# Where a step's store and reload of x are issued: between the high and the low transposes of a tile

**Profiler page.** One profiled execution on the slowest core, in us unless ns is written; L12 is line 12 of the kernel. 1 busy time (PEld: TensorE's weight loads), 2 busy tenths in 40 slices (PEclk: granted clock), 3 DMA queues, 4 the chain that ended last, 5 costly groups with the idle time before them and its releaser, 6 DMA issues. The chain is left out here.

```text
span 445.1 us, 9244 instructions
## 1 busy us (share of the span) xinstructions
PE 431.7 (97%) x3772; PEld 388.7 (87%) x3772; DVE 411.6 (92%) x420; ACT 405.9 (91%) x327; POOL 269.7 (61%) x163
## 2 busy tenths in 40 slices
PE   6999999899999999999999999999999999999995
PEld 5888898789999999999999999999999999988884
DVE  4999999999999999999999899999999999999761
ACT  3959989999999999999999999999999999999930
POOL 0000131457777777777777577677776666699860
PEclk9999999999999999999999999999999999999999
DMA  7993789999999999999999999999999999999995
GB/s 239 400 419 130 130 263 299 295 275 286 263 280 264 249 283 271 289 304 270 280 304 275 277 263 258 290 271 277 267 277 285 284 287 275 288 195 198 205 190 138
DMA packets 166650, 117.84 MB, mean 265 GB/s; under 512 B 149840, under 2 KB 162512, under 8 KB 162512
## 3 DMA queue, kind: packets, MB, share of 16 engines
q1 hardware_dynamic: 166064, 117.26, 99.6%
q10 hardware_dynamic: 544, 0.00, 0.1%
HBM read 75.83 MB, written 4.19 MB: 180 GB/s over the span
## 5 line engine op out<-in xcount | busy, mean ns | idle before, releaser
L343 POOL TENSOR_SCALAR dsum<-den,sigma 128x1 f32<-128x1 f32 x32 | 58.7, 1835 | 132.2 <-ACT e L452 132.2
L587 DVE CUSTOM_DVE_ANT_0 e<-mask,nd_row 128x4096 f32<-128x4096 bf16 x30 | 132.7, 4422 | 0.1
L846 PE MATMUL ps<-h_hi,eT 128*128 128x256 f16 x568 | 125.7, 273 | 2.6 <-DMA eT<-rows 2.1
L847 PE MATMUL ps<-h_lo,eT 128*128 128x256 f16 x568 | 125.7, 272 | 0.0
L864 PE MATMUL ps<-h_hi,eT 128*128 128x256 f16 x456 | 124.3, 273 | 0.0
L866 PE MATMUL ps<-h_hi,eT 128*128 128x256 f16 x456 | 124.3, 273 | 0.0
L865 PE MATMUL ps<-h_lo,eT 128*128 128x256 f16 x456 | 124.3, 273 | 0.0
L358 POOL TENSOR_TENSOR rstd<-veps,powers 128x1 f32<-128x1 f32 x32 | 115.3, 3602 | 10.9 <-DVE veps L634 10.6
L452 ACT ACTIVATE e<-e,ebias 128x4096 f32<-128x4096 f32 x32 | 118.8, 3714 | 2.5
L444 ACT ACTIVATE e<-e,s_col 128x4096 f32<-128x4096 f32 x32 | 118.4, 3702 | 0.0
L614 DVE TENSOR_TENSOR rows<-e,rows 128x2048 f16<-128x2048 f32 (+1 forms) x32 | 72.4, 2262 | 1.3 <-ACT rows L470 1.1
(11 more groups left out here) (79 smaller groups left out, 439.3 us busy)
## 6 DMA issues: line engine op xcount, KB each, us to landing
e<-in_adj_dram SPq DMA_DIRECT2D x32, 2048.0 KB, 8.8
eT<-in_x_dram SPq DMA_DIRECT2D x8, 512.0 KB, 8.7
out_dram<-o_sb SPq DMA_DIRECT2D x32, 128.0 KB, 7.8
xr<-in_x_dram SPq DMA_DIRECT2D x24, 128.0 KB, 8.4
eT<-rows SPq DMA_TRANSPOSE x64, 4.9
early<-in_x_dram SPq DMA_DIRECT2D x1, 1024.0 KB, 10.3
early<-in_L_gnn_W_dram SPq DMA_DIRECT2D x1, 256.0 KB, 3.1
ident<-in_identity_dram SPq DMA_DIRECT2D x1, 64.0 KB, 2.9
```

The costliest lines, as they stand in the source:

```text
L587: nc.vector.tensor_tensor_reduce(out=e32[:, t % NS, :], in0=mask[:], in1=nd_row[:], scale=1.0, scalar=3e38, op0=ALU.add, op1=ALU.min, accu ...
L846: nc.tensor.matmul(sums, hiT[:, j, :], h_hi[:, j, :], start=(j == 0), stop=False)
L847: nc.tensor.matmul(sums, hiT[:, j, :], h_lo[:, j, :], start=False, stop=False)
```

**Timings so far.**

| what | value |
|---|---|
| median of 3 runs | 448.56 us (446.95 to 448.88) |
| profiled execution, its own time | 446.85 us |
| profiled execution, its span | 445.1 us |
| granted TensorE clock, mean | 0.998 |
| TensorE matmul busy | 431.7 us (97%) |
| VectorE busy | 411.6 us (92%) |
| ScalarE busy | 405.9 us (91%) |
| GpSimd busy | 269.7 us (61%) |
| the one large DMA queue, share of 16 engines' span | 99.6% |
| bytes moved | 117.84 MB, mean 265 GB/s |
| median time to landing: `adj` load, store, reload of x, transpose | 8.8, 7.8, 8.4, 4.9 us |
| VectorE's last wait, for the last product | 1.2 us |

**Task.**

```python
h = x @ W.T
src = h @ a1
dst = h @ a2
e = leaky_relu(src[:, None] + dst[None, :], negative_slope=0.2)
e = where(adj == 0, -9e15, e)
attention = softmax(e, axis=1)
return layernorm(x + attention @ h)          # over the features, eps 1e-5
```

**Change tried.** In each step from 5 on, the store of the tile five back is issued right behind the high transpose, and, in each step from 2 on, the reload of x behind it; only then come the low transpose and the load. Before, the reload stood ahead of the high transpose and the store behind the load, except in the last steps, where a store and a reload already stood between the two transposes (`t >= NT - 2`), with the store one place later than after the change.

```diff
@@ -306,11 +306,10 @@
             for t in range(NT):
-                if 2 <= t < NT - 2:
-                    load_x(t)
                 turn_hi(t)
-                if t >= NT - 2:
-                    store(t - 6)
+                if t >= 5:
+                    store(t - 5)
+                if t >= 2:
                     load_x(t)
                 turn_lo(t)
                 if t < NT - NS:
                     load(t + NS)
                 if t == 1:
                     sp.wait_ge(h_ready, NP)
                     sp.dma_start(x_kept, x_v[:, KEPT.start:KEPT.stop:KEPT.step, :]).then_inc(x_kept_in, 16)
-                if 5 <= t < NT - 3 or t == NT - 1:
-                    store(t - 5)
             for t in range(NT - 5, NT):
                 store(t)
```

**Estimate beforehand.** The prediction took TensorE to bound the kernel, with almost no idle spots left. It summed 0 from the middle and 0 from the end to 448.4 us, range 446.4 to 451.0.

**After the run.** Run time went up by 1.0%.

The change made the kernel slower by about 1%: 451.97 us median (448.61 to 454.96, 18 runs) against 447.69 us (446.79 to 449.27, 18 runs) for the kernel before, a ratio of 1.0103 with a 95% interval of 1.0082 to 1.0123. The times also spread more, over 6.4 us where the kernel before spreads over 2.5 us.

What follows compares the result with a forecast made beforehand.

Steps and rivals of the forecast that it cites:

- TensorE bounds the kernel: Between 200 and 300 us TensorE's matmuls fill 100.00 of 100 us; time rises only if a transposed tile comes too late.
- nothing is carried into the next step: Middle steps: low transpose and load start some 0.9 us later, SyncE is free until the next high issue; 0 us.
- The move leaves the work of the queue unchanged: Each step: the change removes no work and no bytes, only moves two issues, 0.44 and 0.45 us, ahead of low transposes.
- The way to slower that was named: Full DMA queue pays 0.9 us per step, 27 times or 24 us, a 12 us lead hides half: about 460 us; slower 0.20.
- The end gains nothing: Last tiles: VectorE's 8.0 us of store waits mostly vanish, but it waited for the last product anyway; 0 us.

**Why the prediction was wrong.**

The prediction was 448.4 us, no difference; the kernel took 451.97 us against 447.69 us before, 4.3 us or about 1% more. The main cause: on the one DMA queue, which has hardly any room, SyncE's time directly behind a transpose is time in which the DMA engines run short of work, and the change puts 0.6 to 1.2 us of issuing there in every step. With SyncE merely kept busy 0.79 us at that place and no transfer moved, the kernel took 460.76 us instead of 448.11 us; with the change in place and an eighth of each load of `adj` left out, so that the queue had room and the last columns of the mask were stale, 447.49 us.

- TensorE bounds the kernel, and time is lost only where a transposed tile comes too late: right in the main. Its idle time grew by 1.21 us between 100 and 300 us and by 2.72 us behind 400 us. The waits named there are mostly for transposed rows, 1.3 us in the middle and 2.2 us at the end.
- The low transpose and the load start later, but SyncE is free again before the next high transpose, so nothing is carried into the next step: this is the step that failed. It took the issuer's spare time for the queue's. SyncE did stay free, for some 4 us at 300 us and for 1.0 us at 229 us, ahead of the longest issue. The queue did not: the issue of a high transpose, held up by what is queued ahead of it, grew from 2.70 us at 110 us to 7.44 us at 230 us, 0.47 us per step, where before it grew 0.20 us per step. When the lead that TensorE has over the transposes was used up, it waited. That the queue had no room stood in the trace of the kernel before: there too the issue had grown, from 2.96 us at 110 us to 4.99 us at 230 us. The prediction read one step behind this stretch, at 279 us, where the issue took 3.01 us.
- The move leaves the work of the queue unchanged, since no byte is added: the bytes are the same, but the conclusion is wrong in the same way. A transfer issued behind the 2 MB load costs nothing, as the DMA engines still have most of 8.8 us of load to do; issued behind a transpose it leaves them short of work. Sixteen rows (16 KB) of the store put between the transposes took the kernel to 455.33 us; the same piece behind the load, 447.22 us.
- The way to slower that was named, a full queue that pays 0.9 us per step for breaking each pair of transposes with copies, half of it hidden by a lead, 460 us: the right queue, at a chance of 0.20, with the price too high and not quite the right reason. It took the whole 0.9 us of SyncE's issuing as lost. The issue of a high transpose grew 0.27 us per step more than before in the ten steps up to 230 us and 0.25 us per step more in the nine from 267 to 377 us, an estimate of some 5 us in all; 4.3 us reached the time.
- Nor is it the breaking of the pair: with the store and the reload behind both transposes and ahead of the load the kernel took 452.62 us, as slow as with the change.
- The end gains nothing: right. VectorE's waits for a store fell from 8.0 to 1.7 us, and it waited 7.8 us for a product there instead. Nor does the new order there cost: with the last four steps issued as before, 452.98 us. These steps, with four transposes per tile, start 5.1 us late (395.67 against 390.58 us at the end of the first issue) and end 4.2 us late (440.28 against 436.06 us at the end of the last).

How much of the 4.3 us is SyncE's issue time and how much the small transfers' own passage was not separated. The gap without a transfer is the larger price: 12.65 us for 24 gaps of 0.79 us, which are 0.73 us longer than before, 17.5 us in all. This suggests that the 256 KB that the change moves in its gaps fill them in part; no run tested that by itself.

**What to carry to other kernels.**

On a queue that is full, as in this kernel, the order of issues decides whether the issuer's own time shows: put small transfers behind the largest one, where the DMA engines have work for several microseconds, and nothing small directly behind a transpose, neither between a pair nor behind it. Whether a queue has room is not told by the issuer's idle time. Look at whether an issue of constant size gets longer from step to step, and over all steps, not in one. Such a backlog can come out late and in another place, here mostly in the last tiles, where a change of their own order did not help.

**What the runs showed of the hardware.**

- A gap of SyncE behind a transpose came back in the DMA engines: where the two issues stood 0.79 us apart, 0.81 us of transfer was lost between them, and 0.31 us in the same step of the kernel before, where they stood 0.06 us apart. The hole began about 1 us after the end of the high issue (112.51). The low transpose whose issue began at 113.30 us moved its data from about 114.5 us, 1.2 us later. "DMA: Bandwidth & Descriptors" of the Trainium skill (Latency and other measured facts) has about 0.6 us to the first byte for a DMA that is issued as this one; for a transpose here it was twice that, and the measurement decides.
- With the backlog the spread of the times over 18 runs went from 2.5 to 6.4 us: the kernel became less steady as well as slower.
